# A decoder layer on one core: the order of an attention step changed, and its normalising moved from VectorE to ScalarE

## The chip, the cores and the metric

One Trainium2 chip, one of its cores. The time is the device time of one execution, in microseconds (us). The kernel is run several times; the median counts. One further execution is taken with the hardware profiler, and all rows below are of that one.

## The reference

The inputs are 64 sequences of 128 tokens with 256 features. Three blocks follow one another, each with a residual and a layer norm without weights behind it:

```python
x = _layernorm(x + attn_ref(x))            # selective scan ("mamba"), 512 inner channels, 16 states
x = _layernorm(x + xattn_ref(x, ctx, ctx)) # retention: q = xpos(x Wq), k = 1/xpos(ctx Wk), v = ctx Wv
x = _layernorm(x + ffn_ref(x))             # shared expert + 2 of 8 routed experts, 512 hidden
def _layernorm(x, eps=1e-05):
    m, v = mean(x), var(x)
    return (x - m) / sqrt(v + eps)
```

The retention block computes `(q k^T * decay) v` in each sequence, where decay is 0.96875 to the power of the distance, and 0 above the diagonal. The feed-forward block adds a shared gated expert to the two experts that a sigmoid router chooses for a token. The change lies in the retention block, in its layer norm, and in the work of the shared expert and the router that is interleaved with them.

## The kernel before, in words

The program has a front part (the scan) and `decoder_back` (line 1768): first a loop of steps with retention, the shared expert and routing, then a loop over tiles of the routed experts. The change is in the loop of steps alone.

Tokens are cut into 16 groups of 4 sequences (`GS`, 512 tokens). `in_steps` (line 1981) runs a first step with attention for group 0 alone, then steps that take attention for group a = g + 1 together with the shared expert and the router for group g, and a last step with the expert part of group 15 alone. Every engine has its own `step` function, which writes out by hand the order of its instructions; engines meet only in semaphores. Two branches of VectorE's order matter: `near_end` is the step with g = 14 (so attention for group 15, the last), and `last` is the same step seen from attention.

TensorE's step (lines 3001 to 3037), in order: the query projection of group a (`project`, two halves of six passes, line 2880), the rank matmuls of group a - 2 (`rank`, lines 2993 and 2996), the value projection (2900), the turning of x2 for group g (2868), the key projection (2880, each half waits for two of VectorE's `parts`), the router (2936), then gate and up projections of the shared expert in four quarters (2956, 2965) with the turning of the logits (2945), the scores (`score`, 2911) and the attention product (`attend`, 2919) between them, then the first half of the down projection (2978), the turning of the next x1 (`turn_x1`, 2868, which waits for the load of x1), and the second half of the down projection. Projections run in three passes, since fp32 operands are split in a rounded high part and a rest: ScalarE writes the high part (`Copy` to fp32r), VectorE the rest (`rest_x1`, `rest_c`, `rest_h_s`).

VectorE's step (lines 2643 to 2723), in order: four multiplications by the sine and cosine tables for q (`xpos_parts`, 2432), the rest of x2_T (2655), the same four for k, `add_bias` for the logits (2481, 2484), `rest_c` for the next group's context (2423), `hidden` 0 and 1 (2493), `rest_h_s` 0, `decay_scores` (2439), `hidden` 2, `rest_h_s` 1 and 2 (2498), `sum_rows_of` (2447: x1 plus the attention product), `hidden` 3, `stats_of` (2453, 2459, mean and variance), the first half of `pick` (2525 to 2531), `rest_x1` (2418), the second half of `pick`, `expert_out` (2568), `place_rows` (2546 to 2558, behind the rank matmuls), and `normalize` (2467, and two small ones at 2471 and 2473 that write each row's token number). In the `near_end` step `stats_of` comes directly behind `sum_rows_of`, and `normalize` before `rest_h_s` 3.

POOL's step (2179): four additions that finish the turned q and k (2185; `score` waits for all of them), the second scatter of group g - 1 (four indirect transfers, 2175), the root for the layer norm (`rstd`, 2192 and 2194), then the first scatter of group g. SP issues the transfers; the load of the next x1 (2075) is issued once both additions of `sum_rows_of` are done, since they read the same buffer. ScalarE's step (2278) copies v, writes the high parts of x2_T, c and the hidden rows, and runs Silu and Sigmoid; at its end stands `round_x1` for the next group.

The buffer x2 has two halves that alternate by group; sum_rows, mean_var and rstd are single.

```python
            def normalize(a, u):
                dve.wait_ge(rstd_ready, a + 1)
                dve.wait_ge(mean_ready, GS * (a + 1))
...
                for s in range(GS):
                    nc.vector.tensor_scalar(x2[:, u, s, 0:D_MODEL], sum_rows[:, s], mean_var[:, s, 0:1], rstd[:, s:s + 1],
                                            ALU.subtract, ALU.mult).then_inc(x2_ready, 1)
```

## Time and profile before

| what | value |
|---|---|
| median of 3 runs | 1731.2 us (1730.51 to 1731.84) |
| the profiled execution | 1730.88 us, its span 1729.0 us |
| busy in the span | TensorE 1652.4 us (96%), VectorE 1329.0 (77%), ScalarE 953.1 (55%), POOL 872.1 (50%) |
| granted TensorE clock | 0.983 of full speed, mean |
| the loop of steps | some 525 to 1057 us of the span |

How to read it: a row of a timeline gives the start, the time taken, the engine, the line, and what is written and read, with "x4" for four instructions in a row merged; what stands in square brackets is how long the engine was idle before and what ended that. PE is TensorE (PEld its weight loads), DVE is VectorE, ACT is ScalarE. All times are in us from the start of the span, unless marked ns. Matmul ends are modelled, and neighbouring matmuls overlap in the rows, so distances are taken from start to start.

### The profile page before, as it was taken

What the parts mean: (1) busy time and instruction counts of PE and PEld (TensorE: products, weight loads), DVE (VectorE), ACT (ScalarE), POOL (GpSimd) and SP (SyncE); (2) the same over time, 40 slices, a digit from 0 to 9 for tenths busy, and PEclk for the clock granted to TensorE, in tenths of its full rate; (3) what the DMA queues carried; (4) which work ended last, traced back from release to release, by engine and by line L of the source; (5) the groups of instructions that cost most, each with busy time, mean ns of one, the idle gap of its engine ahead of it and who ended that gap; (6) DMA issues with size and microseconds to landing.
All of it is one profiled execution on the core that took longest, in us unless ns stands there. A gap on an engine that the chain in (4) does not pass through costs nothing.

```text
span 1729.0 us, 38474 instructions
## 1 busy us (share of the span) xinstructions
PE 1652.4 (96%) x11286; PEld 1491.6 (86%) x11287; DVE 1329.0 (77%) x2688; ACT 953.1 (55%) x1643; POOL 872.1 (50%) x770
## 2 busy tenths in 40 slices
PE   7999986999998999999999998999999999999995
PEld 6777765998986888888888877999999999999995
DVE  6888867888885887777787788777777777777774
ACT  5888876777743334334334345555555655555562
POOL 1111125888961354355345353556566656656564
PEclk9999998999998999999999999999999999999998
DMA  4555556889954332332332344334544544545444
GB/s 150 190 189 189 189 194 219 247 265 258 274 202 145 110 132 100 111 136 99 111 132 99 114 150 119 62 59 88 117 93 98 112 95 103 104 97 112 93 99 116
DMA packets 149263, 240.78 MB, mean 139 GB/s; under 512 B 40960, under 2 KB 104640, under 8 KB 141008
## 3 DMA queue, kind: packets, MB, share of 16 engines
q1 hardware_dynamic: 122608, 203.58, 37.2%
q0 software_dynamic: 26592, 36.46, 11.9%
q8 instruction: 28, 0.46, 0.1%
q14 instruction: 35, 0.29, 0.0%
HBM read 132.30 MB, written 107.68 MB: 139 GB/s over the span
## 4 chain that ended last, share of the span: by engine, by line
PE 47%; DMA 8%; DVE 7%; issue 4%; DVEq 1%; SPq 1%; ACT 1%; POOL 1%; POOLq 0%; ACTq 0%
PE block_banks L3074 16%; PE block_banks L3124 9%; PE block_banks L2880 5%; PE block_banks L2965 4%; PE block_banks L2956 4%; DMA attention_x<-x 3%; PE block_banks L2978 3%; DMA more<-back_y,back_token 3%; PE block_banks L2911 2%; PE block_banks L2919 2%; PE block_banks L3067 1%; DMA back_xe<-sorted 1%; DVE back_sum_rows L2447 1%; PE block_banks L2868 1%; PE block_banks L2936 1%
## 5 line engine op out<-in xcount | busy, mean ns | idle before, releaser
L3074 PE MATMUL block_banks<-back_xe_T,back_w_split 128*128 128x256 f32 x3408 | 437.4, 285 | 2.2 <-DVE back_xe_T L2749 1.5
L3074 PEld LDWEIGHTS block_banks<-back_xe_T,back_w_split 128*128 128x128 f32 x3408 | 418.1, 192 | 2.6 <-issue 1.7
L2337 ACT ACTIVATE back_w_split<-back_w_gu 128x1024 fp32r x142 | 150.8, 1063 | 235.7 <-PE block_banks L3074 231.3
L2730 DVE TENSOR_TENSOR back_w_split<-back_w_gu,back_w_split 128x1024 fp32r<-128x1024 f32 x142 | 174.0, 1226 | 63.6 <-ACT back_w_split L2337 36.0
L3124 PE MATMUL block_banks<-back_w_down,back_he_T 128*128 x1680 | 213.1, 283 | 0.9 <-DVE back_w_down L2412 0.9
L2175 POOL DMA_INDIRECT sorted<-back_x,back_slot x128 | 139.6, 1090 | 141.8 <-DVE back_slot L2558 92.6
L3124 PEld LDWEIGHTS block_banks<-back_w_down,back_he_T 128*128 128x128 f32 x1680 | 206.6, 192 | 1.1 <-issue 1.1
L1573 PE MATMUL block_banks<-front_xn_T,front_w_in_parts 128*128 128x512 f32 x768 | 186.3, 398 | 2.5 <-DVE front_xn_T L1344 1.1
L2211 POOL DMA_INDIRECT acc<-back_y,back_token x71 | 112.3, 1581 | 139.5 <-DVE back_y L2768 136.0
L1573 PEld LDWEIGHTS block_banks<-front_xn_T,front_w_in_parts 128*128 128x128 f32 x768 | 142.5, 189 | 39.7 <-DVE front_conv L1337 7.5
L2218 POOL TENSOR_TENSOR back_he_T<-back_h,back_he_T 128x512 fp32r<-128x512 f32 x71 | 114.4, 1611 | 116.2 <-ACT back_he_T L2355 116.2
L1337 DVE SCALAR_TENSOR_TENSOR front_conv<-block_banks,front_conv_wb,front_conv 128x508 f32<-128x508 f32 (+2 forms) x192 | 140.7, 739 | 33.9 <-ACT front_conv L1121 29.2
L2755 DVE TENSOR_TENSOR back_h<-back_h,block_banks 128x512 f32<-128x512 f32 x142 | 97.1, 683 | 52.3 <-PE block_banks L3074 51.0
L2211 POOL DMA_INDIRECT more<-back_y,back_token x71 | 122.2, 1721 | 21.6 <-issue 21.6
L1726 PE MATMUL block_banks<-front_w_out,front_y_T 128*128 128x256 f32 x512 | 113.2, 379 | 0.0
L1726 PEld LDWEIGHTS block_banks<-front_w_out,front_y_T 128*128 128x128 f32 x512 | 96.2, 190 | 12.4
L2956 PE MATMUL block_banks<-back_x_T,ention_shared_gate_parts 128*128 128x512 f32 x384 | 102.2, 401 | 0.0
L2965 PE MATMUL block_banks<-back_x_T,ttention_shared_up_parts 128*128 128x512 f32 x384 | 99.7, 395 | 0.0
L1003 POOL TENSOR_SCALAR front_rstd<-front_mean_var 128x4 f32<-128x4 f32 x16 | 3.7, 230 | 184.9 <-DVE front_mean_var L1328 184.9
L2349 ACT ACTIVATE back_h<-block_banks 128x512 f32<-128x512 f32 x142 | 83.6, 589 | 21.8 <-PE block_banks L3074 21.7
L2355 ACT ACTIVATE back_he_T<-back_h 128x512 fp32r<-128x512 f32 x142 | 88.0, 620 | 11.2 <-DVE back_h L2755 11.0
L1061 POOL TENSOR_TENSOR front_y_T<-front_y_T,front_gate_in 128x512 f32<-128x512 f32 x64 | 85.6, 1358 | 7.9 <-DVE front_y_T L1467 7.9
(290 smaller groups left out, 3457.6 us busy)
## 6 DMA issues: line engine op xcount, KB each, us to landing
back_xe<-sorted SPq DMA_DIRECT2D x72, 272.0 KB, 2.8
gate_T<-front_gate_T SPq DMA_DIRECT2D x16, 1024.0 KB, 4.9
xc_T<-front_xc_T SPq DMA_DIRECT2D x16, 1024.0 KB, 5.8
front_xc_in<-xc_T SPq DMA_DIRECT2D x16, 1024.0 KB, 7.2
front_gate_in<-gate_T SPq DMA_DIRECT2D x16, 1024.0 KB, 5.9
front_c_rep<-c_parts SPq DMA_DIRECT2D x128, 64.0 KB, 5.4
front_rows_in<-in_x SPq DMA_DIRECT2D x16, 512.0 KB, 7.7
x<-front_x SPq DMA_DIRECT2D x16, 512.0 KB, 3.1
```

The source lines that it names most:

```text
L1337: nc.vector.scalar_tensor_tensor(out[:, :, lag:], now[:, :, :SEQ_LEN - lag], conv_wb[:, j, D_CONV - 1 - lag:D_CONV - lag], out[:, :, lag:] ...
L1573: op = nc.tensor.matmul(dst[:, j % 2], w_in_parts[:, w_part, k, first * P:(first + 1) * P], xn_T[:, u, x_part, k], start=(n == 0), stop=(n ...
L1726: op = nc.tensor.matmul(out[:, s], y_T[:, ug, j, seq(s)], w_out[:, j], start=(j == 0), stop=(j == KI - 1))
L2175: pool.indirect_dma_start(out=d["sorted"][:, :], out_offset=bass.IndirectOffsetOnAxis(ap=slot[:, u, c, s:s + 1], axis=0), in_=x2[:, u, s], ...
L2211: pool.indirect_dma_start(out=d[("acc", "more")[s]][:, :], out_offset=bass.IndirectOffsetOnAxis(ap=token[:, r, s:s + 1], axis=0), in_=y[:, ...
L2218: nc.gpsimd.tensor_tensor(by_chunk(he_T[:, r, 1], 0), h[:, 0], by_chunk(he_T[:, r, 0], 0).bitcast(F32), ALU.subtract).then_inc(e_h_T_ready, 1)
L2337: nc.scalar.activation(w_split[:, r, 0, m].unsqueeze(1), w_gu[:, bass.ds(e, 1), m], ACT.Copy).then_inc(w_high_ready, 1)
L2730: nc.vector.tensor_tensor(w_split[:, r, 1, m].unsqueeze(1), w_gu[:, bass.ds(e, 1), m], w_split[:, r, 0, m].unsqueeze(1).bitcast(F32), ALU. ...
L2956: op = nc.tensor.matmul(ps_wide[:, (2 * i + 2) % 3], w_gate[:, w_part, k, seq(i)], x2_T[:, x_part, k], start=(n == 0), stop=(n == len(PASS ...
L2965: op = nc.tensor.matmul(ps_wide[:, 2 * i % 3], w_up[:, w_part, k, seq(i)], x2_T[:, x_part, k], start=(n == 0), stop=(n == len(PASSES) - 1))
L3074: op = nc.tensor.matmul(dst[:, part, c % 2 * WINDOW:(c % 2 + 1) * WINDOW], w_split[:, r, w_part, m, k * D_FF + c * P:k * D_FF + (c + 1) * ...
L3124: op = nc.tensor.matmul(ps_y[:, s, 0:D_MODEL], he_T[:, r, h_part, k, seq(s)], w_down[:, bass.ds(e, 1), w_part, k], start=(n == 0), stop=(n ...
```

## The change

The normalising of x2 leaves VectorE. VectorE computes `shift` = -mean * rstd (one small instruction per step, `shift_of`), and ScalarE writes x2 = rstd * sum_rows + shift with four Identity activations at the end of its step. What is left on VectorE of `normalize`, the token numbers, is `name_tokens`. Further moves: `rest_c` goes behind `decay_scores`; `sum_rows_of` goes in front of `rest_h_s` 1 and 2; `shift_of` stands behind `rest_x1`; the rank matmuls go between the two halves of the query projection. New waits guard the buffers that are now read by ScalarE (sum_rows, rstd, shift). The buffer `shift` and the semaphore `shift_ready` are added.

```diff
@@ -2188,6 +2190,8 @@
                     scatter(expert[0] - 1, 1 - expert[1], 1)
                 if attention:
                     pool.wait_ge(mean_ready, GS * (a + 1))
+                    if not is_at(a, 0):
+                        pool.wait_ge(x2_ready, GS * a)
                     pool.sem_inc(pool_passed, 1)
                     nc.gpsimd.tensor_scalar(rstd, mean_var[:, :, 1], LN_EPS, None, ALU.add).then_inc(var_eps_ready, 1)
                     pool.wait_ge(var_eps_ready, a + 1)
@@ -2270,6 +2274,16 @@
             def round_c(a):
                 act.wait_ge(c_loaded, 16 * (a + 1))
                 nc.scalar.activation(c_T[:, 0], c_raw, ACT.Copy).then_inc(c_high_ready, 1)
+
+            def normalize(a, u):
+                act.wait_ge(shift_ready, a + 1)
+                act.wait_ge(rstd_ready, a + 1)
+                act.wait_ge(sum_ready, 2 * (a + 1))
+                if not early(a):
+                    act.wait_ge(scattered[u], 8 * TOP_K * GS * (a - u))
+                for s in range(GS):
+                    nc.scalar.activation(x2[:, u, s, 0:D_MODEL], sum_rows[:, s], ACT.Identity, scale=rstd[:, s:s + 1],
+                                         bias=shift[:, s:s + 1]).then_inc(x2_ready, 1)
 
             def high_h_s(g, i):
                 act.wait_ge(h_ready, KF * g + i + 1)
@@ -2325,6 +2339,8 @@
                         w_down_high(e)
                 if attention and not (is_at(a, 0) or is_at(a, GROUPS - 1)):
                     round_x1(a + 1)
+                if attention:
+                    normalize(a, attention[1])
 
             in_steps(act, step)
 
@@ -2443,6 +2459,8 @@
                 dve.wait_ge(x1_loaded, 16 * (a + 1))
                 dve.wait_ge(attended, a + 1)
                 rows = x1_first if is_at(a, 0) else x1
+                if not is_at(a, 0):
+                    dve.wait_ge(x2_ready, GS * a)
                 for s in range(0, GS, 2):
                     nc.vector.tensor_tensor(sum_rows[:, s:s + 2], rows[:, s:s + 2], ps_rows[:, s:s + 2],
                                             ALU.add).then_inc(sum_ready, 1)
@@ -2458,15 +2476,17 @@
                 for s in range(GS):
                     nc.vector.bn_aggr(mean_var[:, s], stats[:, s]).then_inc(mean_ready, 1)
 
-            def normalize(a, u):
+            def shift_of(a):
                 dve.wait_ge(rstd_ready, a + 1)
                 dve.wait_ge(mean_ready, GS * (a + 1))
+                if not is_at(a, 0):
+                    dve.wait_ge(x2_ready, GS * a)
+                nc.vector.scalar_tensor_tensor(shift, mean_var[:, :, 0], -1.0, rstd, ALU.mult, ALU.mult
+                                               ).then_inc(shift_ready, 1)
+
+            def name_tokens(a, u):
                 if not early(a):
                     dve.wait_ge(scattered[u], 8 * TOP_K * GS * (a - u))
-                for s in range(GS):
-                    nc.vector.tensor_scalar(x2[:, u, s, 0:D_MODEL], sum_rows[:, s], mean_var[:, s, 0:1], rstd[:, s:s + 1],
-                                            ALU.subtract, ALU.mult).then_inc(x2_ready, 1)
-                if not early(a):
                     dve.wait_ge(token_ready, 2 * a - 2)
                 nc.vector.tensor_copy(x2[:, u, :, TOKEN_COL:TOKEN_COL + 1],
                                       columns[:, u * GS:(u + 1) * GS].unsqueeze(2)).then_inc(token_ready, 1)
@@ -2660,8 +2680,6 @@
                     w_down_low(0)
                 if expert:
                     add_bias(g)
-                if attention and not is_at(a, GROUPS - 1):
-                    rest_c(a + 1)
                 near_end = is_at(expert and g, GROUPS - 2)
                 last = is_at(attention and a, GROUPS - 1)
                 ahead = attention is not None
@@ -2682,16 +2700,19 @@
                         w_down_low(1)
                 if attention:
                     decay_scores(a)
+                if attention and not is_at(a, GROUPS - 1):
+                    rest_c(a + 1)
                 if is_at(attention and a, 0):
                     constants()
                 if is_at(expert and g, 1):
                     w_down_low(4)
                 if expert:
                     hidden(g, 2, ahead)
+                if attention:
+                    sum_rows_of(a)
+                if expert:
                     rest_h_s(g, 1)
                     rest_h_s(g, 2)
-                if attention:
-                    sum_rows_of(a)
                 if near_end:
                     stats_of(a)
                 if expert:
@@ -2711,16 +2732,20 @@
                 if expert and attention and not near_end:
                     pick(g, u, second=False)
                 if last:
-                    normalize(a, ua)
+                    shift_of(a)
+                    name_tokens(a, ua)
                     rest_h_s(g, 3)
-                elif attention and not is_at(a, 0):
+                elif is_at(attention and a, 0):
+                    shift_of(a)
+                elif attention:
                     rest_x1(a + 1)
+                    shift_of(a)
                 if expert and attention and not last:
                     pick(g, u, first=False)
                     expert_out(g, u)
                     place_rows(g, u)
                 if attention and not last:
-                    normalize(a, ua)
+                    name_tokens(a, ua)
 
             in_steps(dve, step)
 
@@ -2872,8 +2897,8 @@
                 pe.wait_ge(x1_loaded, 16 * (a + 1))
                 turn(x1, x1_turned)
 
-            def project(w, src, done, parts_before=None):
-                for half in range(2):
+            def project(w, src, done, parts_before=None, halves=(0, 1)):
+                for half in halves:
                     if parts_before is not None:
                         pe.wait_ge(parts_ready, parts_before + 2 * half + 2)
                     for n, (w_part, src_part, k) in enumerate(PASSES):
@@ -2887,9 +2912,10 @@
                 else:
                     pe.wait_ge(parts_ready, 8)
                 pe.wait_ge(x1_T_ready, KM * (a + 1))
-                project(w_q, x1_T, q_done)
+                project(w_q, x1_T, q_done, halves=(0,))
                 if not is_at(a, 1):
                     rank(a - 2, 1)
+                project(w_q, x1_T, q_done, halves=(1,))
                 if is_at(a, 1):
                     pe.wait_ge(sum_ready, 2)
                 else:
```

## Rows read from the trace of the kernel before

**Rows 1.** Busy time by stretch: start:end, length, busy (x instructions), clock, DMA, GB/s
```profile
700.00:800.00 100.00, 98.79 (x597) 84.64 (x596) 78.57 (x193) 36.69 (x54) 45.14 (x42) 1.00 0.33 112
```

**Rows 2.** Waits of PE, 540 to 1030: who, for whom, total us, times, longest
```profile
PE block_banks L2868 <- DMA attention_x<-x: 4.5, 12, 1.5
...
PE block_banks L2880 <- DVE attention_parts L2432: 1.3, 7, 0.2
```

**Rows 3.** Timeline of PE, turning of x2 and key projection in two steps
```profile
574.51 1.03 PE L2868 MATMUL block_banks<-attention_ident,back_x 128*128 128x128 f32 x8
575.40 3.01 PE L2880 MATMUL block_banks<-attention_c_T,attention_W_k_parts 128*128 128x512 f32 x12
...
771.12 1.04 PE L2868 MATMUL block_banks<-attention_ident,back_x 128*128 128x128 f32 x8
772.34 3.02 PE L2880 MATMUL block_banks<-attention_c_T,attention_W_k_parts 128*128 128x512 f32 x12 [0.18 <-DVE attention_parts L2432]
```

**Rows 4.** Timeline of PE, down projection and turning of x1 in two steps
```profile
626.95 0.28 PE L2978 MATMUL block_banks<-back_w_down_s_low,back_h_high 128*128 128x256 f32 x1
...
629.92 1.09 PE L2868 MATMUL block_banks<-attention_ident,attention_x 128*128 128x128 f32 x8
...
786.66 1.89 PE L2919 MATMUL block_banks<-attention_v,back_scores_T 128*128 128x256 f32 x8
...
791.12 0.28 PE L2978 MATMUL block_banks<-back_w_down_s_low,back_h_high 128*128 128x256 f32 x1
...
794.41 1.09 PE L2868 MATMUL block_banks<-attention_ident,attention_x 128*128 128x128 f32 x8 [0.26 <-DMA attention_x<-x]
```

**Rows 5.** Timeline of DVE in the same step
```profile
765.10 0.19 DVE L2536 TENSOR_TENSOR back_chosen<-back_hot 128x32 bf16<-128x32 f32 x1
...
768.46 0.19 DVE L2546 TENSOR_TENSOR back_place<-block_banks,back_run 128x32 f32<-128x32 f32 x1 [0.98 <-PE block_banks L2996]
...
769.56 1.38 DVE L2467 TENSOR_SCALAR back_x<-back_sum_rows,back_mean_var,back_rstd 128x256 f32<-128x256 f32 x4
...
771.00 0.68 DVE L2432 TENSOR_TENSOR attention_turned_qk<-block_banks,attention_q_cos 128x512 f32<-128x512 f32 x1
...
778.37 3.15 DVE L2423 TENSOR_TENSOR attention_c_T<-attention_c_raw,attention_c_T 128x1024 fp32r<-128x1024 f32 x1
...
786.95 0.69 DVE L2493 TENSOR_TENSOR back_h_raw<-back_silu_T,block_banks 128x512 f32<-128x512 f32 x1 [2.13 <-PE block_banks L2965]
...
788.94 1.28 DVE L2447 TENSOR_TENSOR back_sum_rows<-attention_x,block_banks 128x512 f32<-128x512 f32 x2
```

**Rows 6.** By line: duration in ns, min/median/max, first and last start
```profile
L2423 DVE TENSOR_TENSOR attention_c_T<-attention_c_raw,attention_c_T x15: 1215/3149/4232, 527.1 to 976.0; 128x1024 fp32r<-128x1024 f32 x15
...
L2366 ACT ACTIVATE back_half_sum<-back_half_sum,back_half_bias,back_half_rstd x58: 585/590/594, 1189.6 to 1705.5; 128x256 f32<-128x256 f32 x58
```

**Rows 7.** Timeline of POOL in the same step
```profile
775.40 5.02 POOL L2185 TENSOR_TENSOR attention_turned_qk<-attention_turned_qk,attention_parts 128x512 f32<-128x512 f32 x4
```

**Rows 8.** Timeline of PE, x2 and key of the first step
```profile
540.21 1.09 PE L2868 MATMUL block_banks<-attention_ident,back_x 128*128 128x128 f32 x8 [0.62 <-DVE back_x L2467]
541.55 3.01 PE L2880 MATMUL block_banks<-attention_c_T,attention_W_k_parts 128*128 128x512 f32 x12 [0.24 <-DVE attention_parts L2432]
```

**Rows 9.** Timeline of DVE and PE around the last group's x2
```profile
1017.24 1.97 PE L2919 MATMUL block_banks<-attention_v,back_scores_T 128*128 128x256 f32 x8
...
1017.87 1.47 DVE L2498 TENSOR_TENSOR back_h_low<-back_h_raw,back_h_high 128x512 fp32r<-128x512 f32 x2
1020.51 1.40 DVE L2453 BATCH_NORM_STATS2 back_stats<-back_sum_rows 128x6 f32<-128x256 f32 x4
...
1025.78 1.09 PE L2868 MATMUL block_banks<-attention_ident,back_x 128*128 128x128 f32 x8 [0.75 <-DVE back_x L2467]
```

**Rows 10.** A later hole of PE, and the stretch behind it (clock third from the end)
```profile
1048.53 0.29 PE L3048 MATMUL block_banks<-back_past,back_columns 127*1 127x72 f32 x2 [2.65 <-DVE back_past L2612]
...
1048.00:1052.00 4.00, 3.47 (x19) 3.34 (x20) 3.60 (x12) 3.20 (x4) 0.47 (x1) 0.65 0.12 45
```

More of the change, by code:

```diff
@@ L1839, in decoder_back @@
         rstd = at("rstd", small + 2.1875, [P, GS])
+        shift = at("shift", small + 2.28125, [P, GS])
         w_row = at("w_row", 194.6875, [P, 2, SUBS])
@@ L1910, in decoder_back @@
         rstd_ready = sem("rstd_ready")
+        shift_ready = sem("shift_ready")
         x2_ready = sem("x2_ready")
```

## The prediction, made before the changed kernel was run

> **What bounds the kernel now.** First I read the page's shares: TensorE is the busiest engine by far, so the question is what its idle moments wait for. The change touches one stage, the loop of steps in which step a does attention for group a and the shared expert for group g = a - 1. The table by stretches shows TensorE busy 98.79 of 100 us there [rows 1]. Fourteen such steps lie between 540 and 1030 us, some 32.9 us each. No other engine bounds that stretch (VectorE 78.57, ScalarE 36.69), so what it may bring is the small holes in TensorE's work. The view of waits puts two reasons to them: turning the next x1 waits for its load (4.5 us in 12 times), and the key projection waits for VectorE's `parts` (1.3 us in 7 times) [rows 2].
>
> I then took the timeline of TensorE and measured from start to start. From the turning of x2 to the first key matmul it is 0.89 us where nothing is late and 1.22 in the step shown [rows 3]; of the fourteen, six are at 1.21 to 1.22, six at 1.09 to 1.10, two at 0.89 to 0.92. That is 6 x 0.33 + 6 x 0.20 + 0.03 = 3.2 us. From the first half of the down projection to the turning of x1 it is 2.97 us in the one step without a hole and 3.29 in a usual one [rows 4]: eleven steps lie 0.18 to 0.43 above, one 0.78, the first 1.55, together 5.4 us.
>
> The start spacing gives 3.2 us where the waits show 1.3, since an idle time only counts from the modelled end of the last matmul. The Trainium skill, "Perfetto Trace Analysis", section "Identifying the Most-Contended Engine", says that matmul busy time is no good measure of how close TensorE is to its roofline, because pipelined matmuls look smaller; the trace agrees (1.3 against 3.2). By the idle times alone the sum below would end at 1729.9, which is a rival.
>
> **The change, part by part.**
>
> *Key wait.* VectorE normalises x2 last in a step: four instructions, 1.38 us, from 769.56, and only at 771.00 begins the `parts` that the key needs [rows 5]. These leave VectorE, and one small instruction (`shift`, at most 0.19 us by its neighbours [rows 5]) comes in earlier, behind `rest_x1`. The rank matmuls move between the two halves of the query projection, so they come half a projection, some 1.4 us, sooner, and VectorE, which idles 0.98 us for them before `place` [rows 5], does not wait any more. Parts then start about 1.38 + 0.98 - 0.2 = 2.2 us sooner, against a hole of 0.33: the whole 3.2 us go, with about 1.8 us to spare. The rank matmuls stand in front of the second query half now, so their choice of experts must be there 1.4 us sooner. It is written by 765.29, and `place` follows the matmuls at 768.46 [rows 5]; less 1.4 that is 767.06, so more than 1 us is left.
>
> *x1 wait.* The load of the next x1 is issued when both `sum_rows` additions are done. They begin at 788.94, behind two `h_low` subtractions, while the attention matmuls they read end at 786.66 + 1.89 = 788.55 [rows 4, 5]. In front of the subtractions they can begin 0.39 us sooner, less some 0.07 for the release: 0.32 us per step (0.23 in the first two). Capped by each step's hole this takes 3.8 of the 5.4 us; SP waits for nothing else there, so the load moves along. Late instead are the two subtractions, by 1.3 us; the down projection needs the first of them a quarter of its 48 passes after its start, and they still end before `hidden` of the last part can start.
>
> *rest_c.* This 1024-column subtraction moves from before the first `hidden` to behind `decay`, in front of the third `hidden`, where VectorE is idle for 2.13 us [rows 5]. What it takes there is not shown: it took 1.22 us at best, 3.15 in the middle and 4.23 at most [rows 6]; the 3.15 began at 778.37, inside POOL's four additions, 775.40 to 780.42 [rows 5, 7]. In its new place those additions are over, since the scores wait for them and `decay` for the scores. I take 1.22, which fits into the hole. Even 3.15 costs nothing: from 784.82, with `hidden` behind it, it ends at 788.6, just as the attention matmuls do. Only beyond 3.2 us does it push `sum_rows`.
> The Trainium skill, "SBUF — State Buffer", section "Who interferes with whom", says that a VectorE instruction with two SBUF inputs blocks against a GpSimd one that reads SBUF, but not against descriptor generation, for which it says so by inference only. By it rest_c costs 1.22 next to POOL's scatter issues; the trace agrees on the first half (3.15 inside the additions).
>
> *ScalarE.* Four Identity activations with scale and bias come to the end of its step; the same form takes 0.59 us [rows 6], the four at most 2.4 us. They run in the 8 us or so in which it waits for the value projection. Between steps they cost nothing: x2 is then ready near 800, and TensorE turns it at 804. The semaphore for `scattered` moves with them and is long passed.
>
> *Rank between the query halves.* A change of matmul form costs the first one about 0.09 (24 passes of 0.12 are 2.88, the spacing 2.97 [rows 4]). One more such change: 0 to 0.1 us a step, I take 0.04, in all +0.6.
>
> *First step.* Nothing hides x2 there. TensorE turns it at 540.21, after 0.62 us of waiting, and the key follows at 541.55, 0.45 above the 0.89 [rows 3, 8]. Four activations started 0.5 us apart and the shift take 2.25 us instead of 1.38, so x2 comes 0.9 us later; the key's own wait goes. Net +0.45; bounds 0 and +0.9.
>
> *Last step (near_end).* Here `stats_of` follows `sum_rows` at once, at 1020.51, and the two subtractions lie before both, from 1017.87, 1.47 us [rows 9]. Behind `sum_rows` they push the statistics by about 1.3 us, as `sum_rows` can't start before its matmuls end, 1017.24 + 1.97 = 1019.21 [rows 9]. The root, the shift and four activations follow, 0.95 us longer than VectorE's normalising. TensorE already waits 0.75 us there for x2 [rows 9], and routing, ranking and the plan of the expert tiles all hang on it. So +2.25 at full price; bounds +0.9 and +2.6, and what the clock adds (below).
>
> *Sum:* -3.2 - 3.8 + 0.6 + 0.45 + 2.25 = -3.7 us. The profiled execution took 1730.88, 0.3 below the median of 1731.2; from the median I get 1727.5.
>
> **The rivals.** A measurement of this kernel can tell about 0.2%, 3.5 us, from no change.
> - *Clock at the end.* TensorE's hole before x2 of the last group grows from 0.75 to 3.0 us. After one of 2.65 us the granted clock was 0.65 over the next 4 us [rows 10], a mix of 2.4 and 1.2 GHz that costs 4 x 0.35 = 1.4 us. On the chain here: 1728.9. For it: the longer hole. Against: work right before it is dense.
> - *The idle times are right, not the spacings.* Then 1.3 go at the key and some 3.3 at x1: -4.6 + 3.3 = -1.3, 1729.9.
> - *The load of x1 lands no sooner,* because what else moves then lengthens it. Only the key's 3.2 go: about 1731.3. Against: the wait rows name the load alone.
> - *Slower: rest_c is held in its new place.* It decides from 3.2 us on. At its longest, 4.23, it ends at 789.05 and `hidden` at 789.7; `sum_rows` starts 0.75 later than now instead of 0.32 sooner, and 14 steps lose 10.5 at x1: -3.2 + 10.5 + 3.3 = +10.6, 1741.8. For it: half of its 15 runs took 3.15 us or more [rows 6]. Against: the order of the additions.
> - *More goes than I cap:* the first step's whole 1.55, no price for the rank: 1725.6.
> That the change doesn't do what it says I leave out: each move is in the program text.
>
> **How the numbers follow.** Forecast 0.42 and more than that 0.08: faster by over 0.2%, 0.50. Clock 0.18, idle times 0.10, load 0.12: within 0.2%, 0.40. rest_c held: 0.10, slower. The range leaves out rest_c held and the far ends of the two tails: 1725.0 to 1732.3; the forecast's own is 1725.6 to 1727.7.
>
> **What would show it.** Right: turning of x2 to key at 0.89 in all steps, down to turning of x1 near 3.0, `sum_rows` starting with the end of the attention matmuls, rest_c near 1.22, and TensorE waiting for ScalarE, about 3 us, before the last x2. Wrong: rest_c above 3.2 us, x1 holes unchanged, a last wait that stays near 0.75, or query halves that take longer than before.

## The result, and the profile after

The changed kernel takes 1722.26 us (median of 5 runs, 1721.3 to 1723.69) against 1731.2 beside it (1729.69 to 1734.46): ratio 0.9946, interval 0.9935 to 0.9957. It went the way that was forecast, and further: 8.9 us where 3.7 were forecast, below the range's lower end of 1725.0. The profiled execution took 1722.76 us (span 1720.9) against 1730.88 (span 1729.0), 8.1 less.

First the stretch of steady steps and the waits of TensorE between 540 and 1030 us (columns as in [rows 1, 2]):
```profile
700.00:800.00 100.00, 99.89 (x620) 86.83 (x619) 70.91 (x184) 43.71 (x68) 43.83 (x44) 1.00 0.37 123
```
```profile
PE block_banks L2893 <- ACT back_x L2285: 4.1, 2, 2.6
PE block_banks L2893 <- DMA attention_x<-x: 0.9, 2, 0.6
```
TensorE is busy 99.89 of 100 us instead of 98.79. VectorE's load fell by 7.7 us per 100 and ScalarE's rose by 7.0. The wait for `parts` is gone, that for x1 is down from 4.5 us to 0.9, and the wait for x2 in the first step and in the last, now for ScalarE's normalising, has grown to 4.1 us. Before, it stood as
```profile
PE block_banks L2868 <- DVE back_x L2467: 1.4, 2, 0.8
```

One steady step of after, timeline of TensorE and VectorE (the lines that answer to [rows 3 to 5]):
```profile
764.91 1.28 DVE L2448 TENSOR_TENSOR attention_parts<-block_banks,attention_q_sin 128x512 f32<-128x512 f32 x2
...
766.40 1.04 PE L2893 MATMUL block_banks<-attention_ident,back_x 128*128 128x128 f32 x8
...
767.19 3.01 PE L2905 MATMUL block_banks<-attention_c_T,attention_W_k_parts 128*128 128x512 f32 x12
...
781.51 1.89 PE L2945 MATMUL block_banks<-attention_v,back_scores_T 128*128 128x256 f32 x8
...
783.49 1.28 DVE L2465 TENSOR_TENSOR back_sum_rows<-attention_x,block_banks 128x512 f32<-128x512 f32 x2 [1.01 <-PE block_banks L2945]
...
785.96 0.28 PE L3004 MATMUL block_banks<-back_w_down_s_low,back_h_high 128*128 128x256 f32 x1
...
788.92 1.09 PE L2893 MATMUL block_banks<-attention_ident,attention_x 128*128 128x128 f32 x8
```
The key follows the turning of x2 by 0.79 (767.19 - 766.40), in all fourteen steps; its `parts` begin 1.49 ahead of the turning, where they began 0.48 behind it. `sum_rows` starts 0.09 behind the end of the attention matmuls (781.51 + 1.89 = 783.40) instead of 0.39. The x1 turn follows the down projection by 2.96 here; behind the first step's 3.67 they run from 2.87 to 3.15, one 3.26. So the wait for x1 is not quite gone: seven of the fourteen are above 2.9, and what they have above 2.87 adds up to 1.9 us (0.8 of it in the first), twice what the view of waits shows.

The two operations whose price was in doubt, by line as in [rows 6]:
```profile
L2439 DVE TENSOR_TENSOR attention_c_T<-attention_c_raw,attention_c_T x15: 1214/1215/1215, 530.8 to 972.6; 128x1024 fp32r<-128x1024 f32 x15
L2285 ACT ACTIVATE back_x<-back_sum_rows,back_shift,back_rstd x64: 583/587/603, 538.0 to 1016.3; 128x256 f32<-128x256 f32 x64
```
And the last step, timeline (answers to [rows 9]):
```profile
1006.74 1.89 PE L2945 MATMUL block_banks<-attention_v,back_scores_T 128*128 128x256 f32 x8
...
1008.72 1.28 DVE L2465 TENSOR_TENSOR back_sum_rows<-attention_x,block_banks 128x512 f32<-128x512 f32 x2 [1.10 <-PE block_banks L2945]
...
1009.92 1.29 DVE L2518 TENSOR_TENSOR back_h_low<-back_h_raw,back_h_high 128x512 fp32r<-128x512 f32 x2
...
1011.13 1.40 DVE L2471 BATCH_NORM_STATS2 back_stats<-back_sum_rows 128x6 f32<-128x256 f32 x4
...
1014.66 0.16 DVE L2484 SCALAR_TENSOR_TENSOR back_shift<-back_mean_var,back_rstd 128x4 f32<-128x4 f32 x1
...
1014.86 2.08 ACT L2285 ACTIVATE back_x<-back_sum_rows,back_shift,back_rstd 128x256 f32<-128x256 f32 x4 [0.57 <-DVE back_shift L2484]
...
1016.99 1.20 PE L2893 MATMUL block_banks<-attention_ident,back_x 128*128 128x128 f32 x8 [2.56 <-ACT back_x L2285]
```
The two `h_low` now stand between `sum_rows` and the statistics, and TensorE waits 2.56 us for x2 instead of 0.75.

**Where the 8.1 us of the profiled execution went,** measured from start to start on TensorE:

| stretch | before | after | |
|---|---|---|---|
| start to first scores (code unchanged) | 525.58 | 526.65 | +1.07 |
| first scores to first value projection | 10.98 | 8.93 | -2.05 |
| first to last value projection (14 steps) | 462.13 | 453.18 | -8.95 |
| on to the last group's down projection | 23.31 | 22.64 | -0.67 |
| on to the turning of the last x2 | 3.78 | 5.59 | +1.81 |
| on to the first expert tile | 30.02 | 30.55 | +0.53 |
| expert tiles to the end (code unchanged) | 673.20 | 673.36 | +0.16 |

Rows 3 to 6 of the table together, called **the loop** below, went from 519.24 to 511.96: -7.28. The other three gave -0.82. They are not the same in each execution, as the experiments show.

### The profile page after: what moved, and what is told of

Same layout as the page of the kernel before. It is cut to its first block, busy times and chain, and to the rows that moved or that the text cites. A ratio compares the mean times of both kernels' runs of the same rounds, so it can differ in the third digit from the quotient of the medians.

```text
span 1720.9 us, 38528 instructions
## 1 busy us (share of the span) xinstructions
PE 1645.6 (96%) x11286; PEld 1489.9 (87%) x11287; DVE 1285.2 (75%) x2640; ACT 983.9 (57%) x1707; POOL 854.2 (50%) x770
## 4 chain that ended last, share of the span: by engine, by line
PE 60%; DMA 3%; DVE 2%; issue 2%; ACT 1%; POOL 0%; SPq 0%; DVEq 0%; ACTq 0%; POOLq 0%
PE block_banks L3100 20%; PE block_banks L3150 10%; PE block_banks L2982 5%; PE block_banks L2991 5%; PE block_banks L2905 5%; PE block_banks L3004 4%; PE block_banks L2926 2%; PE block_banks L2937 2%; PE block_banks L3093 2%; PE block_banks L2893 2%; PE block_banks L2945 2%; DMA more<-back_y,back_token 1%; PE block_banks L2962 1%; DMA attention_x<-x 1%; DMA back_xe<-sorted 1%
## 5 line engine op out<-in xcount | busy, mean ns | idle before, releaser
L2177 POOL DMA_INDIRECT sorted<-back_x,back_slot x128 | 127.0, 992 | 128.1 <-DVE back_slot L2578 80.1
L2215 POOL DMA_INDIRECT more<-back_y,back_token x71 | 117.4, 1653 | 21.6 <-issue 21.6
L2513 DVE TENSOR_TENSOR back_h_raw<-back_silu_T,block_banks 128x512 f32<-128x512 f32 x64 | 43.9, 687 | 63.4 <-PE block_banks L2991 58.0
```

Source lines behind the costliest of these rows:

```text
L2177: pool.indirect_dma_start(out=d["sorted"][:, :], out_offset=bass.IndirectOffsetOnAxis(ap=slot[:, u, c, s:s + 1], axis=0), in_=x2[:, u, s], ...
L2215: pool.indirect_dma_start(out=d[("acc", "more")[s]][:, :], out_offset=bass.IndirectOffsetOnAxis(ap=token[:, r, s:s + 1], axis=0), in_=y[:, ...
```

## The experiments

The kernel before was timed anew beside each group of kernels (medians of 1731.2 to 1734.5 us), and each ratio stands to the runs beside it. Since a ratio is uncertain by some 2 us, the steps in the trace decide. This table has, in us: key, the sum of the 14 spacings from x2 turn to key behind the first; x1, the sum of 13 spacings from down projection to x1 turn behind the first; steps, first to last value projection; tail, last down projection to last x2; loop, as above.

| kernel | key | x1 | steps | tail | loop | ratio (interval) |
|---|---|---|---|---|---|---|
| before | 15.68 | 42.48 | 462.13 | 3.78 | 519.24 | 1 |
| after | 11.06 | 38.47 | 453.18 | 5.59 | 511.96 | 0.9946 (0.9935 to 0.9957) |
| e1 rank whole | 11.08 | 38.71 | 454.41 | 5.60 | 512.94 | 0.9938 (0.9923 to 0.9953) |
| e2 sums late | 11.07 | 42.69 | 457.89 | 4.59 | 514.96 | 0.9967 (0.9955 to 0.998) |
| e3 no ScalarE | 11.08 | 38.92 | 452.83 | 5.02 | 511.53 | 0.9944 (0.9927 to 0.996) |
| e4 rest_c early | 11.08 | 38.68 | 453.01 | 5.61 | 512.02 | 0.9941 (0.9927 to 0.9955) |
| e5 split alone | 11.07 | 42.30 | 457.30 | 4.01 | 514.92 | 0.9965 (0.9953 to 0.9978) |
| e6 ScalarE alone | 11.07 | 43.08 | 458.66 | 4.35 | 516.15 | 0.9968 (0.9953 to 0.9984) |
| e7 ends on VectorE | 11.09 | 38.74 | 452.90 | 4.60 | 511.38 | 0.9938 (0.9921 to 0.9955) |
| e8 moves alone | 15.72 | 38.81 | 457.57 | 5.02 | 516.56 | 0.9982 (0.9971 to 0.9992) |
| e9 old last step | 11.09 | 38.35 | 453.11 | 3.72 | 509.88 | 0.9925 (0.9913 to 0.9938) |
| e10 e9 without ScalarE | 11.10 | 38.48 | 452.54 | 4.10 | 509.53 | 0.993 (0.9917 to 0.9943) |
| e11 after again | 11.07 | 38.48 | 452.46 | 5.59 | 511.70 | 0.993 (0.9916 to 0.9943) |
| e12 e9 again | 11.11 | 38.56 | 453.23 | 3.71 | 509.59 | 0.9926 (0.9913 to 0.994) |

Two kernels were profiled twice (after and e11, e9 and e12), and their loop agrees within 0.3 us; the steps alone differ by up to 0.7 (453.18 and 452.46). The edits below are shown shortened: conditions and waits that come along are left out, and `act:` and `dve:` name the engine whose step a line stands in.

**e1, after with the rank matmuls behind the whole query projection.**
```
-project(w_q, x1_T, q_done, halves=(0,)); rank(a - 2, 1)
-project(w_q, x1_T, q_done, halves=(1,))
+project(w_q, x1_T, q_done); rank(a - 2, 1)
```


> The changed kernel with the rank matmuls behind the whole query projection again. Theory (each part acts only through the hole it closes in TensorE's work): the place step moves by some 0.7 us, the first two parts of the next step then end about 0.3 us before the key needs them, so the key hole stays closed; turning of x2 to key 0.8 to 0.9 us, time 1722 to 1724 us. Rival (the split is what closes the key hole): the spacing goes back to 1.1 to 1.2 us in most steps, time 1726 us or more.


The key spacing stayed at 0.79 (1721.15 us). So the split isn't needed to close the key's hole once the normalising has left VectorE. The loop is 1.0 us longer than after's, but not in every step: two steps are 0.6 us longer between router and scores, where TensorE waits for ScalarE's logits (1.2 us in 2 times in the view of waits). e8, also with the rank whole, has three such waits (0.9 us), before and e6, also whole, have none; that the split prevents them is not shown.

**e2, after with `sum_rows` behind the two `h_low` again.**
```
-sum_rows_of(a)
 rest_h_s(g, 1); rest_h_s(g, 2)
+sum_rows_of(a)
```


> The changed kernel with the row sums behind the two subtractions of the hidden rows again. Theory: the load of x1 starts 0.3 us later, the spacing from the down projection to the turning of x1 goes back from 2.9 to 3.2-3.3 us in most of 14 steps (+4 us or so); the statistics of the last group come 1.3 us sooner; time 1725 us. Rival (the load lands no sooner or later by it): spacing unchanged, time 1721 us.


The x1 spacings went back to those of before, the loop lost 3.0 us, the steps 4.7, and the tail won 1.0 (1727.19 us). The x1 term is the place of the addition alone.

**e3, after with x2 normalised on VectorE,** at the end of its step.
```
-act: normalize(a, u)
-dve: shift_of(a)
+dve: for s in range(GS): tensor_scalar(x2[s], sum_rows[s], mean[s], rstd[s], subtract, mult)
```


> The changed kernel with the normalising on VectorE again, behind the placing of rows; all moves stay. Theory: VectorE reaches the parts of the next step 1.25 us later, some 0.3 us too late for the key, so 13 key spacings grow from 0.79 to about 1.1 us (+4 us); the first and the last group gain about 0.9 us each and the last one part of the slow clock behind it; time 1723.5 to 1725 us. Rival (the moves alone close the hole, the engine of the normalising does not matter): spacing stays near 0.8, time 1720 us.


A miss of my theory: the key spacing stayed at 0.79, and the steps did not get longer. With the rank split, VectorE has its time back without ScalarE. Its 1724.47 us lie inside the expected 1723.5 to 1725 by luck, since the key spacings that were to make them did not come: its loop is as short as after's.

**e4, after with rest_c in its old place.**
```
 add_bias(g)
+rest_c(a + 1)
...
 decay_scores(a)
-rest_c(a + 1)
```


> The changed kernel with rest_c in front of the first hidden part again. Theory: rest_c is held by POOL's additions again (median near 3.1 us instead of 1.22) but nothing of TensorE waits for it: time as the changed kernel, 1722.3 us within 0.7. Rival (its old place was part of the holes): x1 spacings grow in some steps, time 1724 us or more.


No effect on the loop (512.02), though rest_c takes 2.75 us there in the middle of its 15 runs and 3.76 at most.

**e5, before with the split alone (the diff); e6, before with ScalarE's normalising alone,** which is after with the edits of e1, e2 and e4 together.
```
-project(w_q, x1_T, q_done); rank(a - 2, 1)
+project(w_q, x1_T, q_done, halves=(0,)); rank(a - 2, 1)
+project(w_q, x1_T, q_done, halves=(1,))
```


> The kernel before with one edit alone: the rank matmuls between the two halves of the query projection. Theory: VectorE's place step waits 0.98 us less, the parts come 1.0 us sooner, the key hole of 0.2 to 0.33 us closes, and with it the 0.1 us by which even the steps without a visible hole were longer than in the changed kernel; key spacing 0.8 to 0.9 us, time 1726 to 1728 us (from 1731.2). Rival (the hole only closes when VectorE's work shrinks): spacing stays near 1.1, time 1730 to 1731 us.

> The kernel before with the normalising on ScalarE alone: rank, row sums and rest_c in their old places. Theory: parts come 1.1 us sooner, key spacing 0.8 to 0.9 us (-4.5 us); x1 holes stay; the last x2 comes 0.95 us later and the first one 0.9 us; time 1728 to 1729 us. Rival: no hole closes, and the two ends alone make it 1732 to 1733 us.


Each alone brings all fourteen key spacings to 0.79 and leaves x1's as they were. The loop wins 4.3 us in e5 and 3.1 in e6; the medians are 1729.05 us (1726 to 1728 expected) and 1727.3 (1728 to 1729 expected), beside a kernel before at 1733.86. TensorE's waits in e5:
```profile
PE block_banks L2868 <- DMA attention_x<-x: 4.0, 10, 1.6
...
PE block_banks L2880 <- DVE attention_parts L2432: 0.2, 1, 0.2
```
The wait for `parts` is down to the first step's; the one for the load of x1 is that of before.

**e7, after with the first and the last group normalised on VectorE, and the last statistics ahead of the `h_low`.**
```
-act: if attention: normalize(a, u)
+act: if attention and not (first or last): normalize(a, u)
+dve: if first or last: for s in range(GS): tensor_scalar(x2[s], ...)
+dve: if near_end: stats_of(a)
 dve: rest_h_s(g, 1); rest_h_s(g, 2)
-dve: if near_end: stats_of(a)
```


> The changed kernel with the first and the last group normalised on VectorE as before, and in the step of the last group the statistics in front of the two subtractions. Theory: the last x2 is ready some 2.2 us sooner, the slow clock behind its long wait goes (0.5 us), the first x2 comes 0.9 us sooner: 1718.5 to 1719.5 us. Rival (the end is hidden behind loads and the scatter): 1721 to 1722 us.


A miss: the tail won 1.0 us where about twice that was looked for, and the next stretch lost 0.7; the median is 1724.38 us where 1718.5 to 1719.5 was expected. In its trace GpSimd has the root ready at 1016.1, but VectorE is in `place` and `slot` until 1016.64 and normalises only then. The next stretch is longer because the slow clock, which was to go, came: after TensorE's wait of 1.58 us for x2 the clock was 0.53 of full speed from 1020 to 1022 us, and the second half of the down projection follows the x2 turn by 7.45 us instead of 6.21 in before. The length of the wait alone does not decide this, for e1 waits 2.6 us at the same place, keeps the clock at 1.00 and needs 6.22. Stretches behind the last x2 in e7 and in e1 (columns as in [rows 1], the clock third from the end):
```profile
1020.00:1022.00 2.00, 2.00 (x6) 1.16 (x6) 1.86 (x3) 1.41 (x3) 1.39 (x3) 0.53 0.91 350
```
```profile
1018.00:1020.00 2.00, 1.81 (x7) 0.88 (x8) 1.86 (x3) 1.61 (x3) 1.68 (x2) 1.00 0.89 314
```

**e8, after with the rank whole and the normalising on VectorE:** the earlier addition and rest_c alone. Edits of e1 and e3 together.


> The kernel after with the rank whole again and the normalising back on VectorE: only the earlier addition of the rows and the later remainder of c are left. My theory: the addition frees x1 earlier whatever else is done, so the x1 turn stays 2.87 to 3.2 us behind the down projection (13 steps sum to 38.5 to 39.2); the key projection is late again, because nothing gives VectorE its time back ahead of the parts: its start follows the start of VectorE's last pair of parts by a constant 0.74 us in each step, as in the kernel before, and the 14 spacings sum to 15 to 16.5 us. From the first value projection to the last 457.5 to 459 us, some 5 us over the kernel after, time 1726 to 1728. The last x2 turn some 5.0 us behind its down projection. Rival (the moves alone close both holes, and neither the split nor ScalarE was needed): key spacings 0.79, value to value 453 to 454.5.


The key's holes are back (15.72), x1's stay closed (38.81). Its median of 1730.73 is above the 1726 to 1728 expected, beside a kernel before that took 1734.48; the loop won 2.7 us. One step of it, and behind it the times in ns of one `parts` instruction (least, middle, most):
```profile
802.11 1.04 PE L2892 MATMUL block_banks<-attention_ident,back_x 128*128 128x128 f32 x8
...
802.48 1.28 DVE L2446 TENSOR_TENSOR attention_parts<-block_banks,attention_q_sin 128x512 f32<-128x512 f32 x2
...
803.22 2.59 PEld L2904 LDWEIGHTS block_banks<-attention_c_T,attention_W_k_parts 128*128 128x128 f32 x12 [0.31 <-DVE attention_parts L2446]
803.22 3.02 PE L2904 MATMUL block_banks<-attention_c_T,attention_W_k_parts 128*128 128x512 f32 x12
```
```profile
L2446 DVE TENSOR_TENSOR attention_parts<-block_banks,attention_q_sin x30: 677/679/683, 541.4 to 999.1; 128x512 f32<-128x512 f32 x30
```
The first of the two `parts` ends at 802.48 + 0.68 = 803.16, and the key starts 0.06 later: 0.74 behind the start of `parts`, whatever TensorE did before. The idle time is shown on the weight load only; the view of waits puts most of these holes to "issue" (1.1 us in 6 times), 0.2 us to `parts`.

With before, e1, e2, e3, e5, e6 and after, e8 completes a table of the 14 steps by three parts of the change (rest_c stands late in e2 and in the lower row, early in the others; e4 shows no effect of that):

| first to last value projection, us | neither | split | ScalarE | both |
|---|---|---|---|---|
| addition late | 462.13 | 457.30 | 458.66 | 457.89 |
| addition early | 457.57 | 452.83 | 454.41 | 453.18 |

Down each column the early addition wins 4.3 to 4.7. Along each row the split alone wins 4.7 to 4.8 and ScalarE alone 3.2 to 3.5 (its first step is 0.8 to 1.1 longer than with the split, x2 being later there), and both together no more than the split: they close the same hole.

**e9 and e10, the last step in its old order.** e9 is after, but in the last step the rows are added behind the `h_low` and normalised on VectorE; e10 is the same with VectorE's normalising in every step.
```
-act: if attention: normalize(a, u)
+act: if attention and not last: normalize(a, u)
-dve: if attention: sum_rows_of(a)
+dve: if attention and not last: sum_rows_of(a)
 dve: rest_h_s(g, 1); rest_h_s(g, 2)
+dve: if last: sum_rows_of(a)
...
-dve: if last: shift_of(a)
+dve: if last: for s in range(GS): tensor_scalar(x2[s], ...)
```


> The kernel after, but in the last attention step the rows are added behind the two h_low and normalised on VectorE, as before the change. My theory: the 14 steady steps are unchanged (value to value 452.5 to 453.7), and the last step gets back the 1.8 us that the change put there: down half to the last x2 turn 3.8 to 4.2 us in place of 5.6, down half to the first tile 33.8 to 35 in place of 36.1; time 1.2 to 2 us under the kernel after measured beside it, 1720 to 1721.5. Rival (the last step's loss is given back in the tail anyway, because the next stage waits for the scattered rows or for a clock that rises no sooner): down half to first tile 35.8 to 36.4 and no change of the time.

> The kernel after with the normalising on VectorE in every step, and the old place of the addition in the last step: of the change only the split rank, the earlier addition and the moved remainder are left. My theory: ScalarE's part is worth nothing in the steady steps once the rank is split: key spacings 0.79 in all of them, value to value 452.5 to 453.7, the first step's key spacing 1.3 in place of 0.85, last x2 turn 3.8 to 4.2 us behind its down half; time within 1 us of the variant with the old last step alone, 1720 to 1722.5. Rival (ScalarE's part gives slack that the parts need in some steps): some key spacings of 0.9 to 1.2, value to value 454 to 456, time 2 us over that variant.


e9 took 1720.53 us, e10 1723.03. Last step of e9:
```profile
1007.36 1.28 DVE L2465 TENSOR_TENSOR back_sum_rows<-attention_x,block_banks 128x512 f32<-128x512 f32 x2
...
1008.55 1.40 DVE L2471 BATCH_NORM_STATS2 back_stats<-back_sum_rows 128x6 f32<-128x256 f32 x4
...
1012.10 1.38 DVE L2493 TENSOR_SCALAR back_x<-back_sum_rows,back_mean_var,back_rstd 128x256 f32<-128x256 f32 x4
...
1013.54 1.09 PE L2904 MATMUL block_banks<-attention_ident,back_x 128*128 128x128 f32 x8 [0.68 <-DVE back_x L2493]
```
TensorE waits 0.68 again in place of 2.56, the tail is 3.72, the loop 2.1 us shorter than after's. e10 has the same loop (509.53) with nothing on ScalarE, so ScalarE's part of the change adds nothing to the loop once the rank is split. e10's median is 2.5 above e9's, as the rival had it, but without the longer key spacings that the rival rests on; in its profiled execution (1722.57 us) the expert stage took 677.62 us, 4 above after's, which its edits don't touch. Whether that raised the other runs too is not shown.

**e11 and e12, after and e9 side by side.**


> The kernel after once more, beside the next run and on the same chip. My theory: what the edits set repeats (value to value 452.8 to 453.5 us, key spacings 0.79, last x2 turn 5.6 behind its down half), and what they do not touch falls anew: the stretch from the first scores to the first value projection is either about 9 or about 11.3 us, by where TensorE's clock rises, and the front and the tiles differ by 1 to 2 us. Ratio to the kernel before 0.994 to 0.9955. Rival (the 2 us at the start of the loop belong to the change): 8.9 us again, and the ratio below 0.9945.

> The variant with the old last step again, beside the kernel after. My theory: 1.2 to 2.2 us under the kernel after in the medians of this call, down half to last x2 turn 3.7 against 5.6. Rival (the difference of the earlier calls was that of the chip's state): medians within 0.8 us of each other.


1721.7 and 1719.83 us: e9 is ahead by 1.9 in the medians, as the loop has it (2.1), though the intervals of the two ratios overlap. In e11 the first stretch took 9.09 us again and the ratio was 0.993, below the 0.994 to 0.9955 expected: both were the rival's marks. What is open of it stands below.

## Why the prediction was wrong

**The step that failed** is the choice of the floors, the shortest spacing that a hole can close to: "0.89 where nothing is late" for the key and "2.97 us in the one step without a hole" for x1. Neither was free. These rows of before were not among those I had read; first the 0.89 step, then a usual one (timeline of VectorE), and the load of x1 ahead of the 2.97 (timeline, and the time to landing of that one load):
```profile
574.66 1.28 DVE L2432 TENSOR_TENSOR attention_parts<-block_banks,attention_q_sin 128x512 f32<-128x512 f32 x2
...
771.60 1.28 DVE L2432 TENSOR_TENSOR attention_parts<-block_banks,attention_q_sin 128x512 f32<-128x512 f32 x2
```
```profile
626.08 0.34 SPq L2075 DMA_DIRECT2D attention_x<-x  x1
```
```profile
DMA to landing us min/median/max: 3.8/3.8/3.8
```
The keys started at 575.40 and 772.34 [rows 3], both 0.74 behind `parts`. In all fifteen steps of before, and of e8, the key starts 0.74 behind `parts` (within 0.01 us): VectorE set it in each, in the 0.89 steps too. The load landed at 626.08 + 3.8 = 629.9, and x1 was turned at 629.92 [rows 4]: that step waited for its load as well, by about 0.1. With the wait really gone the floors are 0.79 and 2.87. The rows at 575.40 and 629.92 carry no idle time and no releaser, and I took that for no wait; by the prediction's own warning that idle times count from the modelled end, it was not enough.

The median came out 5.2 us below the forecast. The floors are the largest single term of that, 1.4 at the key and 0.4 at x1; with them put right the forecast is 1725.7, still inside the stated range. What took the time out of the range as well is the first step's x1 wait (0.6 more than forecast), the price of the rank split (0.3), small spacings that the sum did not have (0.9), and 1.6 outside the loop, for which the prediction had no term.

Term by term, forecast against the profile of after:

- **Key wait,** -3.2: -4.6 (15.68 to 11.06). Fourteen times the 0.10 that the floor was too high is the whole difference. The mechanism held: `parts` start 1.97 us sooner against the 2.2 worked out. But two parts of the change each would have done (e5, e6).
- **x1 wait,** -3.8: -4.9 (13 steps -4.0, the first -0.85). `sum_rows` comes 0.30 sooner, as worked out (0.32); the cap by the step's hole cut too much, for the same reason (13 steps: -3.6 forecast). In the first step, where 0.23 was taken, 0.85 went: `sum_rows` came 0.21 sooner there, and the load itself took 4.63 us instead of 5.28. In the repeat e11 it took 4.00, so this part is not steady. The 3.8 also holds more than its text says: one step, with `sum_rows` 0.95 behind the matmuls, is in it with its whole 0.78; with 0.32 there it is 3.4.
- **rest_c,** 1.22 taken: 1.215 in all 15, and moving it back changes nothing (e4). The slower rival is out. Eleven of the 15 run beside one of POOL's scatter issues and four do not, at the same 1.21 to 1.22. The Trainium skill, "SBUF — State Buffer", section "Who interferes with whom", infers that such an instruction takes only the read side of the ports that VectorE and GpSimd share, and descriptor generation needs the write side. The trace agrees: the eleven take no longer than the four.
- **ScalarE,** nothing between steps: right. Four take 2.08 us, and TensorE waits for them in two steps only.
- **Rank split,** +0.6: query to value is 0.11 longer in each of 14 steps (+1.5), value to x2 turn 0.08 shorter (-1.2): +0.3 net. The 0.09 for a change of form was read from the late 2.97; at 2.87 nothing is left of it. But the first matmul behind the rank is followed 0.08 later than others in both kernels, in before in the value projection, in after in the second query half, so that price only moves.
- **First step,** +0.45: x2 came 0.89 later and the key's spacing fell by 0.49, +0.40.
- **Last step,** +2.25, and 0 to 1.4 for the clock: +1.81 to x2 and +0.53 behind it, +2.34. The clock fell behind the hole, to 0.78 in the stretch below, where the same place of before, 1025 to 1030 us, shows 1.00: the second half of the down projection follows the x2 turn by 6.98 instead of 6.21. So the clock rival was there, at 0.8 of its 1.4, but not in each execution: it came in after, e4 and e11, and in e1 with the same hole it did not. e9 and e12 (tail 3.72, loop 2.1 shorter) show that most of the term can be had back.
- **Not in the sum:** the router follows the key 0.03 sooner and the query the x1 turn 0.02 sooner in each step, and 0.2 elsewhere, in all -0.9.

The stretch of after behind the last x2 (columns as in [rows 1], the clock third from the end):
```profile
1015.00:1020.00 5.00, 2.77 (x12) 1.50 (x13) 2.18 (x4) 4.02 (x7) 3.74 (x4) 0.78 0.56 179
```

The terms add up to -4.6 - 4.9 + 0.3 + 0.4 + 2.3 - 0.9 = -7.4, within rounding the loop's -7.28. The median moved by 8.9, so some 1.6 us lie outside the loop. In e11 the median moved by 11.3 (1721.7 beside 1733.04) with the same loop, so what lies outside differs between sets of runs. **Part of that stays open.** The stretch from the first scores to the first value projection takes either 8.8 to 9.2 us (after, e1, e6, e9 to e12) or 11.0 to 11.6 (the other seven), by when TensorE's clock goes from 1.2 to 2.4 GHz. Stretch 530 to 535 us, before and then after:
```profile
530.00:535.00 5.00, 4.79 (x14) 3.89 (x15) 1.36 (x6) 0.00 (x0) 0.00 (x0) 0.62 0.85 307
```
```profile
530.00:535.00 5.00, 4.12 (x20) 3.42 (x19) 4.10 (x10) 0.00 (x0) 0.00 (x0) 1.00 0.39 112
```
No part of the change decides it: e2 and e4 have ScalarE and are long, e10 has not and is short, and this stretch does not wait for the normalising. Yet six of the eight kernels or repeats with ScalarE in the first step are short, and one of the six without. Whether the change makes the early rise likelier was not settled by one profile each.

## What to carry to other kernels

Before a spacing is taken as the floor of a hole, line up the releaser's end with the start in that very step; if start minus end is the same in the "free" step and the late ones, the step is not free, and the floor is lower. Undo each part of a change on both sides (from before and from after): two parts that close the same hole both look useless when either is taken out of after, and each looks like the whole gain when it alone is put into before. A reordering that pays in a steady step can cost in the last one, where what it pushes back is the chain: give the last step its old order.

## What was not expected of the hardware

- A matmul released late by 0.1 us (0.89 against 0.79) shows no idle time and no releaser in its row. Its weight load gives it away: the key's loads begin with its first matmul at 575.40 in before, and 0.03 ahead of it, while x2 is still being turned, in after.
- Identity activations of 128x256 with scale and bias from SBUF come every 0.50 us at 0.587 each, so four take 2.08, not 2.4.
- After 8 us without matmuls (517.5 to 525.6 in before) the clock was 0.50, its lower level of 1.2 GHz. In the same code it came back between 529 and 530 us in after, 3 us behind the first scores, and between 533 and 534 in before, 8 us behind them: 2 us of the kernel's time hang on it.
- The same hole of 2.6 us before the last x2 was followed by 0.50 from 1018 to 1020 us in after and by 1.00 in e1.
